# Two mixtures of experts with the first product's weights stationary, and GpSimd's gathers unrolled

## What was changed

- In both mixtures the first product is turned round: the expert's weights are the stationary operand and xT is the moving one, so that h comes out transposed and its own transposes (and their PSUM banks and copies) go. The pipeline is three steps deep instead of four.
- VectorE copies the two blocks' expert weights out of the table into a slot (gu7, up12), ahead of the product; it reads the expert's number into a register for that, and TensorE no longer does.
- The second mixture's first bias moves from VectorE's add into ScalarE's relu, as a column that lies behind each expert's weights. Its broadcast load goes.
- GpSimd's loops for the gathers of both mixtures and of the output are unrolled. The indices are read from the table itself, without the copy into a small tile, and the first gathers have no waits.

```diff
             def pool(self, pool):
                 pool.wait_ge(self.d.table, 1)
-                with pool.Fori(0, self.d.N // 8) as quad:
-                    for s in range(4):
-                        pool.wait_ge(self.x_in[s], quad * 32)
-                        pool.tensor_copy(self.at[:, s, :], self.d.tokens[:, bass.ds((quad * 4 + s) * 2, 2)]).then_inc(self.at_ready, 1)
-                        pool.wait_ge(self.at_ready, quad * 4 + s + 1)
-                        pool.wait_ge(self.turned, quad * 4 + s + 1)
-                        alone(pool)
-                        for n in range(2):
-                            pool.indirect_dma_start(out=self.x[:, s, n, :], ..., ap=self.at[:, s, n:n + 1] ...)
+                for i in range(self.d.N // 2):
+                    s = i % 4
+                    if i >= 4:
+                        pool.wait_ge(self.turned, i + 1)
+                        pool.wait_ge(self.x_in[s], i // 4 * 32)
+                    alone(pool)
+                    for n in range(2):
+                        pool.indirect_dma_start(out=self.x[:, s, n, :], ..., ap=self.d.tokens[:, i * 2 + n:i * 2 + n + 1] ...)
...
         def pe_experts(pe):
                     for n in range(2):
-                        for k in range(KC):
-                            mm = pe.matmul(ps[:, 2 + c % 2, n * 2 * INTER:(n + 1) * 2 * INTER], g7.xT[:, c, n, k, :],
-                                           W_GU[:, k, bass.ds(up[n], 1), :].rearrange("p a m -> p (a m)"), start=(k == 0), stop=(k == KC - 1))
+                        for h in range(2):
+                            for k in range(KC):
+                                mm = pe.matmul(ps[:, 2 + c % 2, (n * 2 + h) * P:(n * 2 + h + 1) * P], gu7[:, c, n, k, h * INTER:(h + 1) * INTER],
+                                               g7.xT[:, c, n, k, :], start=(k == 0), stop=(k == KC - 1))
                     mm.then_inc(gu_done, 1)
-                if there(i - 2):
-                    c = (s - 2) % 4
-                    pe.wait_ge(h7_ready, i - 1 + 2)
-                    pe.wait_ge(hT7_ready, i - 1)
-                    for n in range(2):
-                        mm = pe.transpose(ps[:, 4 + c % 2, n * P:(n + 1) * P], h7[:, c, n, :], ident)
-                    mm.then_inc(h7_turned, 1)
...
         def dve_experts(dve):
+                if there(i):
+                    up = [expert_of(dve, d5, i * 2 + n, E5 - 1) for n in range(2)]
+                    dve.wait_ge(gu_done, i + 1)
+                    for n in range(2):
+                        ins = dve.tensor_copy(gu7[:, s, n], W_GU[:, :, bass.ds(up[n], 1), :].rearrange("p k a m -> p k (a m)"))
+                    ins.then_inc(gu7_ready, 1)
                 if there(i - 1):
                     c = (s - 1) % 4
                     dve.wait_ge(silu7, i)
-                    dve.wait_ge(h7_turned, i)
-                    dve.tensor_tensor(h7[:, c], sg7[:, c], ps[...][:, :, INTER:], ALU.mult).then_inc(h7_ready, 1)
+                    dve.wait_ge(dn_done, i)
+                    dve.tensor_tensor(hT7[:, c], sg7[:, c], ps[...][:, :, 1, :], ALU.mult).then_inc(hT7_ready, 1)
                 if there(i - 2):
-                    dve.tensor_copy(hT7[:, c].rearrange("p n t -> p (n t)"), ps[:, 4 + c % 2, 0:2 * P]).then_inc(hT7_ready, 1)
-                if there(i - 3):
                     ...
                     dve.tensor_copy(y7[:, c].rearrange("p n d -> p (n d)"), ps[:, 6 + c % 2, :]).then_inc(y7_ready, 1)
...
         def pe_experts12(pe):
-                            mm = pe.matmul(ps[:, 2 + c % 2, n * HID:(n + 1) * HID], g12.xT[:, c, n, k, :],
-                                           W_E1[:, k, bass.ds(up[n], 1), :].rearrange("p a m -> p (a m)"), start=(k == 0), stop=(k == KC - 1))
+                            mm = pe.matmul(ps[0:HID, 2 + c % 2, n * P:(n + 1) * P], up12[:, c, n, k * HID:(k + 1) * HID],
+                                           g12.xT[:, c, n, k, :], start=(k == 0), stop=(k == KC - 1))
...
-                        mm = pe.transpose(ps[0:HID, 4 + c % 2, n * P:(n + 1) * P], h12[:, c, n, :], ident)
...
         def act_experts12(act):
-                    act.activation(hT12[0:HID, c].rearrange("p n t -> p (n t)"), ps[0:HID, 4 + c % 2, 0:2 * P], ACT.Relu).then_inc(hT12_ready, 1)
+                    for n in range(2):
+                        ins = act.activation(hT12[0:HID, c, n, :], ps[0:HID, 2 + c % 2, n * P:(n + 1) * P], ACT.Relu,
+                                             bias=up12[0:HID, c, n, KC * HID:KC * HID + 1])
...
         def dve_experts12(dve):
-                    for n in range(2):
-                        ins = dve.tensor_tensor(h12[:, c, n, :], ps[:, 2 + c % 2, n * HID:(n + 1) * HID],
-                                                b_e1[:, bass.ds(bias[n], 1), :].rearrange("p a m -> p (a m)"), ALU.add)
+                    for n in range(2):
+                        ins = dve.tensor_copy(up12[:, s, n, :], W_E1[:, bass.ds(up[n], 1), :].rearrange("p a m -> p (a m)"))
...
         def pool_output(pool):
-            with pool.Fori(0, NT // SLOTS13) as turn:
-                for s in range(SLOTS13):
-                    pool.wait_ge(back13_in[s], turn * 16)
-                pool.tensor_copy(at13, d10.sloti[:, bass.ds(turn * SLOTS13, SLOTS13), :]...).then_inc(at13_ready, 1)
-                pool.wait_ge(at13_ready, turn + 1)
-                for s in range(SLOTS13):
-                    pool.wait_ge(sum13_ready, turn * SLOTS13 + s + 1)
-                    alone(pool)
-                    pool.indirect_dma_start(out=back13[:, s, :], ..., ap=at13[:, s:s + 1] ...)
+            for t in range(NT):
+                s = t % SLOTS13
+                if t >= SLOTS13:
+                    pool.wait_ge(back13_in[s], t // SLOTS13 * 16)
+                    pool.wait_ge(sum13_ready, t + 1)
+                alone(pool)
+                pool.indirect_dma_start(out=back13[:, s, :], ..., ap=d10.sloti[:, t, 0:1] ...)
```

More of the change, by code:

```diff
@@ L1383, in __init__ @@
                 self.x = take(4 * 2 * D).rearrange("p (s n d) -> p s n d", s=4, n=2)
-                self.at = take(4 * 2, I32).rearrange("p (s n) -> p s n", s=4)
                 self.xT = take(4 * 2 * KC * P).rearrange("p (s n k t) -> p s n k t", s=4, n=2, k=KC)
-                self.at_ready = sem(name + "_at_ready")
                 self.x_in = [sem(f"{name}_x_in{s}") for s in range(4)]
@@ L1392, in pool @@
                 pool.wait_ge(self.d.table, 1)
-                with pool.Fori(0, self.d.N // 8) as quad:
-                    for s in range(4):
-                        pool.wait_ge(self.x_in[s], quad * 32)
-                        pool.tensor_copy(self.at[:, s, :], self.d.tokens[:, bass.ds((quad * 4 + s) * 2, 2)]).then_inc(self.at_ready, 1)
-                        pool.wait_ge(self.at_ready, quad * 4 + s + 1)
-                        pool.wait_ge(self.turned, quad * 4 + s + 1)
-                        alone(pool)
-                        for n in range(2):
-                            pool.indirect_dma_start(out=self.x[:, s, n, :], out_offset=None, in_=self.source,
-                                                    in_offset=bass.IndirectOffsetOnAxis(ap=self.at[:, s, n:n + 1].bitcast(U32), axis=0)
-                                                    ).then_inc(self.x_in[s], 16)
+                for i in range(self.d.N // 2):
[5 more added lines that the diff above has]
+                    for n in range(2):
+                        pool.indirect_dma_start(out=self.x[:, s, n, :], out_offset=None, in_=self.source,
+                                                in_offset=bass.IndirectOffsetOnAxis(ap=self.d.tokens[:, i * 2 + n:i * 2 + n + 1].bitcast(U32), axis=0)
+                                                ).then_inc(self.x_in[s], 16)
             def pe(self, pe, i, s):
@@ L1624, in build @@
         g7 = Gather("moe", d5, z_dram)
-        sg7, h7, hT7 = (take(4 * 2 * P).rearrange("p (s n i) -> p s n i", s=4, n=2) for _ in range(3))
+        GUW = KC * 2 * INTER
+        gu7 = take(4 * 2 * GUW).rearrange("p (s n k m) -> p s n k m", s=4, n=2, k=KC)
+        sg7, hT7 = (take(4 * 2 * P).rearrange("p (s n t) -> p s n t", s=4, n=2) for _ in range(2))
         y7 = take(4 * 2 * D).rearrange("p (s n d) -> p s n d", s=4, n=2)
         y_dram = nc.dram_tensor("y_dram", (d5.N * P, D), F32, kind="Internal").ap()
+        gu7_ready = sem("gu7_ready")
         gu_done = sem("gu_done")
         silu7 = sem("silu7")
-        h7_ready = sem("h7_ready")
-        h7_turned = sem("h7_turned")
         hT7_ready = sem("hT7_ready")
@@ L1659, in pe_experts @@
             pe.sem_inc(gu_done, 4)
-            loaded = {}
+            pe.sem_inc(dn_done, 4)
             def step(i, u, there):
                 s = u % 4
-                if there(i - 1):
-                    up = loaded[u] = [expert_of(pe, d5, (i - 1) * 2 + n, E5 - 1) for n in range(2)]
-                if there(i - 3):
```

(120 more changed lines are left out.)

## What the kernel has to compute

```python
# first mixture (z: normed input; tidx, tw: the four picked experts and their weights)
g = jnp.einsum('th,eih->tei', x, gate_w)          # 256 -> 128
u = jnp.einsum('th,eih->tei', x, up_w)            # 256 -> 128
h = jax.nn.silu(g) * u
yo = jnp.einsum('tei,ehi->teh', h, down_w)        # 128 -> 256
routed = jnp.einsum('te,teh->th', combine, yo)

# second mixture, for a token t with its expert e
h = relu(x[t] @ weights1[e] + bias1[e])           # 256 -> 64
y = relu(h @ weights2[e] + bias2[e])              # 64 -> 256
```

## Where the time went without the edit

| | |
|---|---|
| time, median of 3 | 2136.46 us |
| the profiled execution: time, span | 2132.75 us, 2130.7 us |
| mean granted clock of TensorE | 0.864 |
| TensorE matmul busy | 1692.0 us (79%) |
| VectorE busy | 1255.1 us (59%) |
| ScalarE busy | 903.7 us (42%) |
| GpSimd busy | 598.2 us (28%) |
| granted clock, 1350 to 1550 us (first mixture) | 1.00 |
| granted clock, 1900 to 2090 us (second mixture) | 0.50 |
| first mixture's gathers start | 1304.0 to 1550.0 us, 144 of them |
| output stage, from GpSimd's first index copy | 2073.9 us to the end |

### One profiled run, no edit

The page is one execution under the profiler, slowest core; times in us unless marked ns, Lnnn a source line. Parts: engine busy times, 40 slices in busy tenths (PEclk is TensorE's granted clock), DMA queues, the critical chain, the costliest instruction groups (busy, mean ns, idle before and its releaser), DMA issues. The chain is left out here.

```text
span 2130.7 us, 28852 instructions
## 1 busy us (share of the span) xinstructions
PE 1692.0 (79%) x7776; PEld 1047.5 (49%) x7777; DVE 1255.1 (59%) x2322; ACT 903.7 (42%) x1672; POOL 598.2 (28%) x729
## 2 busy tenths in 40 slices
PE   5859999999957999999479437999945899729980
PEld 3522333333324565655256225777733677618870
DVE  4658777777822588887744694333334777471222
ACT  3626777777742655555411135222212444222210
POOL 4520000000000123231110003665537774005425
PEclk9978999999988999999679757999977999855555
DMA  3532222221120000000041001444543331134334
GB/s 104 169 123 61 55 56 58 61 56 52 44 72 1 0 1 0 0 1 0 1 177 39 10 0 54 155 147 147 145 131 89 90 97 53 34 98 114 116 86 155
DMA packets 101498, 151.99 MB, mean 71 GB/s; under 512 B 17245, under 2 KB 81885, under 8 KB 100573
## 3 DMA queue, kind: packets, MB, share of 16 engines
q1 hardware_dynamic: 82206, 98.42, 14.1%
q0 software_dynamic: 19200, 52.45, 9.3%
HBM read 97.99 MB, written 52.43 MB: 71 GB/s over the span
## 5 line engine op out<-in xcount | busy, mean ns | idle before, releaser
L576 DVE TENSOR_REDUCE arena<-ps 128x2 f32<-128x1024 f32 x256 | 304.0, 1220 | 72.7 <-PE ps L400 67.7
L536 ACT ACTIVATE arena<-ps 128x512 f32<-128x512 f32 x512 | 290.7, 599 | 120.2 <-PE ps L421 112.7
L1402 POOL DMA_INDIRECT arena<-z_dram,arena x208 | 199.5, 959 | 158.1 <-PE ps L1412 90.2
L421 PE MATMUL ps<-arena 99*128 99x512 bf16 x512 | 192.8, 388 | 9.3 <-ACT arena L536 4.1
L400 PE MATMUL ps<-arena 96*128 96x512 bf16 x512 | 161.0, 398 | 18.7 <-DMA arena<-split_dram 16.4
L421 PEld LDWEIGHTS ps<-arena 99*128 99x128 bf16 x512 | 48.7, 96 | 209.4 <-ACT arena L536 155.7
L1419 ACT ACTIVATE arena<-ps 128x512 f32<-128x512 f32 x104 | 62.2, 598 | 187.8 <-PE ps L1412 187.8
L1774 POOL DMA_INDIRECT arena<-y_dram,arena x128 | 128.9, 1007 | 42.9 <-issue 35.4
L1678 PE MATMUL ps<-arena 128*128 x576 | 138.1, 383 | 0.5 <-issue 0.5
L431 PE MATMUL ps<-arena 128*32 128x512 f32 x1024 | 137.3, 608 | 1.1 <-ACT arena L536 1.0
L908 PE MATMUL ps<-arena 128*128 128x256 f32 x512 | 118.9, 393 | 18.9 <-ACT arena L985 18.9
(11 more groups left out here) (260 smaller groups left out, 3372.5 us busy)
## 6 DMA issues: line engine op xcount, KB each, us to landing
y_dram<-arena SPq DMA_DIRECT2D x104, 256.0 KB, 2.2
arena<-split_dram SPq DMA_DIRECT2D x384, 64.0 KB, 2.2
split_dram<-arena SPq DMA_DIRECT2D x8, 1536.0 KB, 5.4
z_dram<-arena SPq DMA_DIRECT2D x16, 512.0 KB, 2.9
arena<-in_w_gu SPq DMA_DIRECT2D x1, 4096.0 KB, 16.0
out<-arena SPq DMA_DIRECT2D x16, 256.0 KB, 2.5
arena<-z_dram,arena POOLq DMA_INDIRECT x208, 2.8
arena<-y_dram,arena POOLq DMA_INDIRECT x160, 2.8
```

The costliest lines, as they stand in the source:

```text
L421: pe.matmul(ps[:, 4 + c % 2, :], k6[0:QROWS, r, h, kt * P:(kt + 1) * P], q6[0:QROWS, r, h, :], start=True, stop=True).then_inc(s2_done, 1)
L536: act.activation(pT[:, kt % 2, h, :], ps[:, 4 + c % 2, :], ACT.Exp).then_inc(exp_done, 1)
L576: dve.tensor_reduce(nmax[:, qt, 2 * hp:2 * hp + 2], ps[:, 2 * hp:2 * hp + 2, :], AX.X, ALU.max, negate=True).then_inc(max_done, 1)
L1402: pool.indirect_dma_start(out=self.x[:, s, n, :], out_offset=None, in_=self.source, in_offset=bass.IndirectOffsetOnAxis(ap=self.at[:, s, n ...
```

## Timing with the edit

Run time went down by 4.5%.

The kernel after takes 2037.33 us (median of 4 runs, 2032.09 to 2038.07), the kernel before in the same comparison 2135.53 us. The ratio is 0.9545, with a 95% interval of 0.953 to 0.956: 98 us less. The profiled execution took 2038.07 us with a span of 2036.1 us; TensorE's mean granted clock went from 0.864 to 0.892.

What follows compares the result with a forecast made beforehand. TensorE was taken to pace both mixtures and GpSimd the output; savings of 14 + 5 + 9 + 4 + 10 = 42 us gave about 2094 us, drawn down to 2088 by a possible clock rise, range 2035 to 2110.

Steps and rivals of the forecast that it cites:

- That TensorE sets the pace of the first mixture: First mixture: TensorE takes 3.25 us a step at full clock, also after the last gather, so GpSimd isn't the bound.
- That its step falls from 3.25 to 3.05 us, as two short matmuls cost what a long one did: First mixture: sixteen 128-column instructions take about 1.75 us, h transposes go; 14 us saved over 72 steps.
- That 5 us more go by a shorter pipeline and quicker gathers: First mixture: 5 us more saved by a shorter pipeline and gathers without index copies.
- That all 72 steps of the first mixture take 3.25 us: First mixture before: the 3.25 us step was applied to all 72 steps in forecasting 14 us saved.
- That the second mixture stays at half clock, 13 us, and the clock's gain lies outside the sum: Second mixture: step 4.59 to 4.32 us saves 9 us, filling 4; full clock, up to 50 us more, given 45%.
- the sum's 2094: Whole kernel: savings of 14 + 5 + 9 + 4 + 10 = 42 us, giving about 2094 us.
- That the output stage loses 10 us: Output stage, GpSimd's: three gaps of 3 us around index copies and the first copy go, 10 us.
- The way to a slower end, VectorE's weight copies and GpSimd's gathers in each other's way: First mixture: they hold each other up, VectorE paces at 3.9 us; 47 us lost, 23 gained elsewhere, 2160 us; slower 0.07.

## Looking back

### Why the prediction was wrong

The forecast was 2088 us, 48 us less, and the measured change is 98 us less. The main cause of the measured outcome is TensorE's clock in the second mixture: it went from 0.50 to 1.00, the step from 4.59 us to 2.98 on average (2.52 at best), and the stage from 163.3 to 112.0 us. With nothing changed in the old kernel but that stage's first product streaming its 64 columns twice, the clock rose too (0.94 from 1940 to 2040 us), the stage fell to 132.6 us and the kernel got 29 us faster. The second cause is fewer reads of experts' numbers by TensorE's sequencer in the first mixture, about 19 of the 32.6 us that this stage lost.

- **That TensorE sets the pace of the first mixture:** right. **That its step falls from 3.25 to 3.05 us, as two short matmuls cost what a long one did:** right in kind, at 3.09 us; over 72 steps 11.5 us of the 14 forecast. VectorE, which was to be left idle for half a microsecond a step, has 1.15 us (93.94 us busy of 150). **That 5 us more go by a shorter pipeline and quicker gathers:** about 3, as the first down product starts 15.2 us behind the routing table where it had started 18.4 behind it; with the gathers unrolled alone the stage lost 2.2 us.
- **That all 72 steps of the first mixture take 3.25 us:** wrong, and this is one of the two failed steps. The starts within one step were taken for the whole stage. In each turn of the loop two steps took 4.67 and 4.42 us, 2.6 us over, since TensorE's sequencer read four experts' numbers in them. The change leaves it two in every step, with VectorE reading the others, and has 0.16 us over at a turn. Eight turns make about 19 us. With two reads in every step of the old kernel (the down product of the two steps taking expert 0's weights for it) the kernel was 19 us faster, 15.0 of them in this stage; with four in every step it was 57 us slower. The trace of before showed it: TensorE was busy for 184.59 of the 200 us from 1350 to 1550, which one step can't tell.
- **That the second mixture stays at half clock, 13 us, and the clock's gain lies outside the sum:** wrong, the other failed step. The way was named (a denser stream, a rise to full, the step at GpSimd's 2.5 us, up to 50 us more), but it had 45% and stood aside from the central time; it came, with 2.52 us a step at best and 51 us in all, 38 more than the sum had. The forecast didn't weigh it either: 45% of 50 us is 22, and it went only 6 us below the sum's 2094. What should have raised its chance was in the rows of before: of a step's 4.59 us the product took 1.60 for eight instructions with 64 moving columns each, 0.20 apiece, while the h transposes took 0.43 for two with 128, hardly more apiece for twice the columns. If the transposes' time was all streaming, about half of the product's time was not; that is an estimate from these spacings, and no view shows it directly.
- **That the output stage loses 10 us:** right, 9.3 us. With GpSimd's gathers unrolled and nothing else changed the kernel was 17 us faster, 9.4 of them in the output.
- **The way to a slower end, VectorE's weight copies and GpSimd's gathers in each other's way:** it didn't come. VectorE's 128x512 copies took 0.43 us at the median, and the gathers of the first mixture 971 ns on average from 1350 to 1500 us, against 958 before. The Trainium skill (SBUF — State Buffer, section "SBUF: two separate sides") warns that a float32 copy from SBUF to SBUF on VectorE shuts GpSimd out of the port pair that the two share, so that it can't write a DMA's descriptors meanwhile. In this trace, with two such copies in every step, the gathers are only 13 ns longer.

The Trainium skill (TensorE: Matmul & The Clock Gate, section "What's actually happening") has the clock at half by default and released by how busy the engine was of late. Taken with the profile's busy time, that rule would have the second mixture before at full clock, for TensorE shows 120.00 us busy of 120 there; the trace has 0.50. The measurement decides: the profile's busy share doesn't tell the clock here, and the clock rose when each instruction of the product streamed 128 columns instead of 64.

The sum after the fact, from the traces: 32.6 us in the first mixture (11.5 by the step, about 19 by the reads, the rest at its start), 51.3 in the second, 9.3 in the output; the parts that the change leaves alone add 1.4, which makes 94.6 between the two profiled executions.

Open stays what exactly in the stream raises the clock. A product with 128x128 weights and 128 moving columns did it, and so did one with 128x64 weights and 128; no run had 64 columns with a lighter weight load. Not tried either was how the 51 us of the second mixture divide between the clock, the missing transposes and the missing index copies, beyond this: with the columns streamed twice in the old kernel the stage went to 132.6 us, with the gathers unrolled and two reads in every step as well to 116.3, and with the turned product to 112.0.

### What to carry to other kernels

Read a stage's pace over all its steps, not over one: two slow steps of eight hid 19 us here, and "issue" before them pointed at the sequencer's reads, which can be counted. Where the granted clock is 0.50 although the engine shows no gap, as here, matmuls with few moving columns behind a full weight load are worth a try: in this kernel streaming 64 columns twice, for nobody to read, paid 29 us. And before crediting a restructured product, make the edits around it alone: here gathers unrolled, two reads a step and the columns streamed twice brought 79 of 98 us without a turned product. That kernel only measures a share and isn't one to use, as the fewer reads leave some down products with the wrong expert's weights.

### What the runs showed of the hardware

- TensorE stayed at a granted clock of 0.50 through 120 us without a gap between instructions. When the first product streamed 128 instead of 64 columns, the clock rose in the third step of the stage. Once up it held through gaps of up to 1.26 us ahead of the x transposes: in the kernel after, with TensorE busy for 22.11 of 30 us, the clock was 0.98. It didn't hold through all: in the old kernel with the columns streamed twice it fell to half for about a step behind gaps of 2.92 and 1.89 us.

```profile
1950.00:1980.00 30.00, 22.11 (x128) 15.44 (x126) 8.21 (x24) 9.74 (x24) 8.19 (x9) 0.98 0.89 143
```

- The same row has the DMA engines busy to 0.89 for 143 GB/s, where 1890 to 1950 had 0.71 for 181. Most steps there take 3.2 to 4.0 us with TensorE waiting for gathers, which with the last steps' waits costs some 10 us in all. The transfers of the last blocks take longer; why was not tried.
- A read of a register's value from SBUF by TensorE's sequencer has a load of 0.30 us at the median and arithmetic behind it; two a step stay hidden behind 3.09 us of matmuls, four bring a step of 3.25 us to 4.3.
